# Mixing a batch with three fp32r products of high and low parts in place of one plain fp32 product

**Profiler page.** One profiled execution on the slowest core, in us unless ns is written; L12 is line 12 of the kernel. 1 busy time (PEld: TensorE's weight loads), 2 busy tenths in 40 slices (PEclk: granted clock), 3 DMA queues, 4 the chain that ended last, 5 costly groups with the idle time before them and its releaser, 6 DMA issues.

```text
span 162.6 us, 3678 instructions
## 1 busy us (share of the span) xinstructions
PE 156.8 (96%) x1268; PEld 154.2 (95%) x1268; DVE 94.6 (58%) x265; ACT 62.6 (38%) x191; POOL 17.2 (11%) x51
## 2 busy tenths in 40 slices
PE   6999899999999999999999999999999999999991
PEld 5689899999999999999999999999999999999990
DVE  3376658787755555556666555555556666555552
ACT  3565446665333323333333333323333333333230
POOL 7901100000000000000000000000000000000000
PEclk9995999999999999999999999999999999999999
DMA  3980321233343433223234433333233331111113
GB/s 74 295 294 10 113 86 72 81 114 129 129 133 129 129 129 121 96 112 123 102 104 129 129 129 129 129 129 127 91 112 121 101 106 55 69 65 65 67 69 131
DMA packets 11584, 18.40 MB, mean 113 GB/s; under 512 B 2287, under 2 KB 2943, under 8 KB 11569
## 3 DMA queue, kind: packets, MB, share of 16 engines
q1 hardware_dynamic: 10864, 18.16, 33.2%
q10 hardware_dynamic: 576, 0.01, 0.2%
q0 software_dynamic: 128, 0.05, 0.1%
HBM read 9.77 MB, written 8.39 MB: 112 GB/s over the span
## 4 chain that ended last, share of the span: by engine, by line
PE 94%; ACT 2%; DVE 1%; issue 1%; POOL 0%; DVEq 0%; POOLq 0%; ACTq 0%
PE pm L384 57%; PE px L368 16%; PE pm L406 5%; PE pz L397 4%; PE pm L463 2%; PE pz L393 2%; PE pq L414 2%; PE pq L384 1%; PE pq L453 1%; PE pm L419 1%; ACT tail_w L593 0%; PE pz L430 0%; ACT yT_h L532 0%; ACT tail_w L590 0%; DVE out_sb L678 0%
## 5 line engine op out<-in xcount | busy, mean ns | idle before, releaser
L384 PE MATMUL pm<-WT_h,yT_h 128*128 128x280 f32 (+1 forms) x248 | 76.2, 307 | 0.5 <-DVE yT_l L633 0.5
L384 PE MATMUL pm<-WT_l,yT_h 128*128 128x280 f32 (+1 forms) x248 | 71.1, 287 | 0.0
L384 PE MATMUL pm<-WT_h,yT_l 128*128 128x280 f32 (+1 forms) x248 | 70.9, 286 | 0.0
L384 PEld LDWEIGHTS pm<-WT_h,yT_h 128*128 128x128 f32 x248 | 46.9, 189 | 0.9 <-DVE yT_l L633 0.7
L384 PEld LDWEIGHTS pm<-WT_l,yT_h 128*128 128x128 f32 x248 | 47.0, 189 | 0.0
L384 PEld LDWEIGHTS pm<-WT_h,yT_l 128*128 128x128 f32 x248 | 46.6, 188 | 0.0
L368 PE MATMUL px<-ablk,x_sb 128*128 (+1 forms) x248 | 33.0, 276 | 0.0
L644 DVE SCALAR_TENSOR_TENSOR small<-wsum_s,aggb_col,pm 128x24 f32<-128x24 f32 x31 | 7.4, 239 | 41.0 <-PE pm L384 41.0
L368 PEld LDWEIGHTS px<-ablk,x_sb 128*128 128x128 f32 x248 | 30.5, 193 | 0.0
L547 ACT ACTIVATE tail_s<-pz 48x128 fp32r<-48x128 f32 x31 | 8.4, 272 | 46.8 <-PE pz L397 46.8
L340 POOL CAST tail_s<-bias_rows 3x128 fp32r (+1 forms) x32 | 9.5, 298 | 132.8 <-PE pm L406 126.5
(11 more groups left out here) (103 smaller groups left out, 118.2 us busy)
## 6 DMA issues: line engine op xcount, KB each, us to landing
x_sb<-in_x_dram SPq DMA_DIRECT2D x32, 256.0 KB, 2.8
out_dram<-out_sb SPq DMA_DIRECT2D x31, 256.0 KB, 2.0
Wb_sb<-in_L_ffn_W_base_dram SPq DMA_DIRECT2D x4, 256.0 KB, 3.7
out_dram<-out_sb SPq DMA_DIRECT2D x2, 128.0 KB, 1.8
W_sb<-in_L_cond_W_dram SPq DMA_DIRECT2D x2, 64.0 KB, 2.5
cond_sb<-in_cond_dram SPq DMA_DIRECT2D x1, 64.0 KB, 2.2
bias_rows<-aggb_hl SPq DMA_DIRECT2D x3, 16.0 KB, 2.4
b_col<-in_L_cond_b_dram ACTq DMA_DIRECT2D x2, 0.5 KB, 2.5
```

The lines of the kernel that those rows point to most:

```text
L384: last = pe.matmul(pm_of(g, j)[:, half, 0:COLS[half]], s[:, j % YBUFS, k, :], w[:, k, half, 0:COLS[half]], start=(k == 0 and n == 0), stop ...
```

**Starting point.**

- median time: 164.45 us (164.4 to 164.54)
- the profiled execution: its time, its span: 164.38 us, 162.6 us
- TensorE (PE) busy: 156.8 us, 96%
- VectorE (DVE), ScalarE (ACT), GpSimd (POOL) busy: 58%, 38%, 11%
- chain that ended last: PE 94%, of it the mix on px (L368) 16%
- granted TensorE clock, mean: 0.989 of full speed
- one tile in the steady loop: 4.43 us
- VectorE and ScalarE busy, 40 to 60 us: 11.70 us and 6.92 us of 20
- first mix starts, third mix (tile 2) starts: 15.28 us, 20.04 us
- block-diagonal build of the first 8 tiles on VectorE: 11.58 to 13.84 us
- first bias rows copied by GpSimd: 19.18 us

**Reference program.**

```python
# x (128, 32, 512), cond_128 (128, 128), everything float32
h = gelu(cond @ W0 + b0); h = gelu(h @ W1 + b1)
att = softmax(h @ W2 + b2)                              # (128, 8)
agg_w = einsum('bk,koi->boi', att, weight[..., 0])      # (128, 32, 32), one matrix for each batch
agg_b = att @ bias_k
y = einsum('boi,bih->boh', agg_w, x) + agg_b[:, :, None]   # the mix: (128, 32, 512)
result = einsum('bsd,od->bso', y, W_base) + b_base         # 512 x 512
ax = einsum('bsd,rd->bsr', y, A_w)                         # R = 16
probs = softmax(einsum('bsd,ed->bse', y, router_w))        # E = 8
mixed = einsum('bseq,bse->bsq', einsum('bsr,erq->bseq', ax, cores), probs)
out = x + result + 2.0 * einsum('bsr,or->bso', mixed, B_w)
```

**Change tried.** x_sb and ablk are each split into an fp32r copy (x_h, a_h) and an fp32r remainder (x_l, a_l). Each of the four mixing products of a tile becomes three: x_h with a_h, x_h with a_l, x_l with a_h. ScalarE makes x_h and VectorE x_l, in two buffers, one tile ahead of the mix. GpSimd makes a_h and a_l for tiles 0 and 1 before the loop, for tiles 2 to 7 after the bias rows of tile 0, and for tiles 8 to 31 after those of tile 4.

```diff
--- before.py
+++ after.py
@@ -117,6 +117,10 @@
         tail_w = sb("tail_w", [P, O], F32R)
 
         x_sb = sb("x_sb", [P, GROUP, D])
+        x_h = sb("x_h", [P, 2, D], F32R)
+        x_l = sb("x_l", [P, 2, D], F32R)
+        a_h = sb("a_h", [P, TILES, SPT, CH], F32R)
+        a_l = sb("a_l", [P, TILES, SPT, CH], F32R)
         yT_h = sb("yT_h", [P, YBUFS, DC, P], F32R)
         yT_l = sb("yT_l", [P, YBUFS, DC, P], F32R)
         small = sb("small", [P, SM])
@@ -193,6 +197,7 @@
         zT_ps, zT_ok = sem("zT_ps"), sem("zT_ok")
         mT_ps, mT_h_ok, mT_l_ok = sem("mT_ps"), sem("mT_h_ok"), sem("mT_l_ok")
         brow_ok = sem("brow_ok")
+        x_h_ok, x_l_ok, a_h_ok, a_l_ok = sem("x_h_ok"), sem("x_l_ok"), sem("a_h_ok"), sem("a_l_ok")
 
         tail_ps = [sem("tail_ps0"), sem("tail_ps1")]
         final_ok = [sem("final_ok0"), sem("final_ok1")]
@@ -330,7 +335,6 @@
             pool.tensor_copy(core6[:], cores_sb[:].unsqueeze(1).to_broadcast([P, COPIES, R])).then_inc(core6_ok, 1)
             pool.wait_ge(bw3_ok, 1)
             pool.wait_ge(core6_ok, 1)
-            pool.wait_ge(rows_back, 16 * 3)
 
             def bias_rows_of(g, j):
                 m = tile_of(g, j)
@@ -340,11 +344,30 @@
                 pool.tensor_copy(tail_s[BIAS:BIAS + NBIAS, par, :],
                                  bias_rows[BIAS:BIAS + NBIAS, bass.ds(m * P, P)]).then_inc(brow_ok, 1)
 
-            for j in range(GROUP):
-                bias_rows_of(0, j)
-            with pool.Fori(1, GROUPS) as g:
-                for j in range(GROUP):
-                    bias_rows_of(g, j)
+            def weight_parts(n, t0, t1):
+
+                pool.tensor_copy(a_h[:, t0:t1], ablk[:, t0:t1]).then_inc(a_h_ok, 1)
+                pool.wait_ge(a_h_ok, n + 1)
+                pool.tensor_tensor(a_l[:, t0:t1], ablk[:, t0:t1], a_h[:, t0:t1].bitcast(F32),
+                                   ALU.subtract).then_inc(a_l_ok, 1)
+                pool.wait_ge(a_l_ok, n + 1)
+
+            def step(g, j):
+                bias_rows_of(g, j)
+                if is_tile(g, j, 0):
+                    pool.wait_ge(brow_ok, 1)
+                    weight_parts(1, 2, HEAD)
+                if is_tile(g, j, SPT):
+                    pool.wait_ge(ablk_a, 1 + SPT)
+                    pool.wait_ge(ablk_d, 1 + SPT)
+                    pool.wait_ge(brow_ok, 1 + SPT)
+                    weight_parts(2, HEAD, TILES)
+
+            pool.wait_ge(ablk_a, 1)
+            pool.wait_ge(ablk_d, 1)
+            weight_parts(0, 0, 2)
+            pool.wait_ge(rows_back, 16 * 3)
+            run(pool, step)
 
 
 
@@ -354,19 +377,24 @@
             def mix(g, j):
 
                 t = tile_of(g, j)
-                pe.wait_ge(ld_x[j], 16 * (g + 1))
+                if first(g, j):
+                    pe.wait_ge(a_l_ok, 1)
+                if is_tile(g, j, 2):
+                    pe.wait_ge(a_l_ok, 2)
                 if is_tile(g, j, HEAD):
-                    pe.wait_ge(ablk_a, 1 + SPT)
-                    pe.wait_ge(ablk_d, 1 + SPT)
+                    pe.wait_ge(a_l_ok, 3)
+                pe.wait_ge(x_l_ok, t + 1)
                 if not is_tile(g, j, 1):
                     wait_past(pe, yT_l_ok, t - 1)
                 if is_tile(g, j, 1):
                     pe.wait_ge(aggb_l_ok, 1)
                     pe.wait_ge(aggb_col_ok, SPT)
-                moving = ablk[:, bass.ds(t, 1), :, :].rearrange("p t s o -> p (t s o)")
                 for k in range(DC):
-                    last = pe.matmul(yT_bank(g, j)[:, k * P:(k + 1) * P], x_sb[:, j, k * P:(k + 1) * P], moving,
-                                     start=True, stop=True)
+                    for n, (x_part, a_part) in enumerate(((x_h, a_h), (x_h, a_l), (x_l, a_h))):
+                        last = pe.matmul(yT_bank(g, j)[:, k * P:(k + 1) * P],
+                                         x_part[:, j % 2, k * P:(k + 1) * P],
+                                         a_part[:, bass.ds(t, 1), :, :].rearrange("p t s o -> p (t s o)"),
+                                         start=(n == 0), stop=(n == 2))
                 last.then_inc(yT_ps, 1)
 
             def product(g, j, half, k0=0, k1=DC):
@@ -532,6 +560,11 @@
                 act.activation(yT_h[:, j % YBUFS].rearrange("p c t -> p (c t)"), yT_bank(g, j),
                                ACT.Copy).then_inc(yT_h_ok, 1)
 
+            def high_x(g, j):
+                act.wait_ge(ld_x[j], 16 * (g + 1))
+                wait_past(act, yT_ps, tile_of(g, j) - 1)
+                act.activation(x_h[:, j % 2, :], x_sb[:, j, :], ACT.Copy).then_inc(x_h_ok, 1)
+
             def exps(g, j):
                 act.wait_ge(nmax_ok, tile_of(g, j) + 1)
                 act.activation(eprob[:], small[:, R:SM], ACT.Exp, bias=nmax[:, 0:1],
@@ -581,6 +614,8 @@
                            ACT.Copy).then_inc(arT_h_ok, 1)
             high_w(2)
             high_w(3)
+            high_x(0, 0)
+            high_x(0, 1)
             act.wait_ge(ablk_zero_d, 1)
             act.wait_ge(agg_ps, 1)
             block_diagonal(0, HEAD)
@@ -592,6 +627,7 @@
             act.wait_ge(ld_bb, 16)
             act.activation(tail_w[BASE:BASE + NBASE, :], bb_rows[BASE:BASE + NBASE, :], ACT.Copy).then_inc(bb_h_ok, 1)
             high_yT(0, 0)
+            high_x(0, 2)
             high_yT(0, 1)
 
             def low_rank_weights():
@@ -606,6 +642,8 @@
                     high_mT(*r)
                 exps(g, j)
                 high_yT(*ahead(g, j, 2))
+                if real(*ahead(g, j, 3)):
+                    high_x(*ahead(g, j, 3))
                 if first(g, j):
                     low_rank_weights()
                     act.wait_ge(ablk_zero_p, TILES // HEAD - 1)
@@ -636,6 +674,10 @@
                 dve.wait_ge(yT_h_ok, tile_of(g, j) + 1)
                 low(yT_l[:, j % YBUFS].rearrange("p c t -> p (c t)"), yT_bank(g, j),
                     yT_h[:, j % YBUFS].rearrange("p c t -> p (c t)")).then_inc(yT_l_ok, 1)
+
+            def low_x(g, j):
+                dve.wait_ge(x_h_ok, tile_of(g, j) + 1)
+                low(x_l[:, j % 2, :], x_sb[:, j, :], x_h[:, j % 2, :]).then_inc(x_l_ok, 1)
 
             def small_columns(g, j):
                 m = tile_of(g, j)
@@ -715,6 +757,8 @@
                 WT_h[:, :, 0, OH:OH + SM]).then_inc(arT_l_ok, 1)
             low_w(2)
             low_w(3)
+            low_x(0, 0)
+            low_x(0, 1)
             dve.wait_ge(ablk_zero_d, 1)
             dve.wait_ge(agg_ps, 1)
             block_diagonal(0, HEAD)
@@ -736,6 +780,7 @@
             dve.wait_ge(wsum_h_ok, 1)
             low(tail_w[BIAS:BIAS + 1, :].rearrange("p (h o) -> p h o", h=2), sums[BIAS:BIAS + 1, :, 0:OH],
                 tail_w[BIAS:BIAS + 1, :].rearrange("p (h o) -> p h o", h=2)).then_inc(wsum_l_ok, 1)
+            low_x(0, 2)
             low_yT(0, 1)
             dve.wait_ge(bb_h_ok, 1)
             low(tail_w[BASE:BASE + 1, :], bb_rows[BASE:BASE + 1, :], tail_w[BASE:BASE + 1, :]).then_inc(bb_l_ok, 1)
@@ -758,6 +803,8 @@
                 if real(*r):
                     final(*r)
                 low_yT(*ahead(g, j, 2))
+                if real(*ahead(g, j, 3)):
+                    low_x(*ahead(g, j, 3))
                 if first(g, j):
                     low_rank_weights()
                     dve.wait_ge(ablk_zero_p, TILES // HEAD - 1)
```

**Estimate beforehand.** The prediction took TensorE to bound the kernel, busy 96% of the span with 94% of the chain. It summed 164.45 + 14 (mix products) + 3 (longer start) = 181.5 us, range 175 to 223.

**Outcome.** Change in run time: +15.9%.

The changed kernel took 192.08 us (median of 10 runs, 188.81 to 196.72) against 164.49 us before (10 runs): 1.159 times the time, 95% interval 1.153 to 1.165. The profiled execution took 190.67 us, its span is 188.9 us.

The account below looks back on a forecast made before the run.

Parts of the forecast that it names:

- The price of a short fp32r product: Mix in every tile: each product 0.11 us, bound by its stationary load; 0.44 us more per tile, 14 us over 32 tiles.
- The two rivals on the price: Mix: loads hide, 0.06 us a product, 162 us (faster: 0.06); or 0.22 us a product, about 222 us (no own chance).
- The work of VectorE and ScalarE in the loop: Steady loop: x splits take about 0.6 us each per tile on VectorE and ScalarE and fit into their idle time.
- The start, forecast at 3 us: Start: weight splits of tiles 2 to 7, x splits ahead of block-diagonal build, tile 5's bias rows held up; 3 us added.
- GpSimd's rate: GpSimd's copy and subtraction of weights: about 1.1 columns per ns, from clearing; some 2 us for tiles 2 to 7.
- The wait forecast before the mix of tile 2: Start: GpSimd's copy and subtraction, some 2 us, follow bias rows that came at 19.2 us; that mix started at 20.0.

**Why the prediction was right in its direction and range, and its start 9 us too short.**

The change made the kernel 27.6 us slower by the medians of all executions (192.08 against 164.49 us), and 26.3 us by the spans of the two profiled ones (188.9 against 162.6 us), which the parts below explain. The profiled execution took 190.7 us, and the runs below are set against that; the forecast was 181.5 us. The main cause, shown by experiment: a mix is now twelve fp32r products of 128 moving columns, each costing 0.111 us because it loads 128 stationary columns, where four plain fp32 products were eight passes at the same 0.111 us. That is 0.45 us in each of 32 tiles, 14.4 us. The rest, some 12 us, lies in the tiles up to 8, where TensorE came to wait for GpSimd's splits of the weights and for a VectorE instruction that GpSimd held: 3.8 us up to the transpose of z in the first tile, and 8.0 us at one GpSimd subtraction ahead of tile 8.

- **The price of a short fp32r product.** The prediction took 0.11 us, bound by the stationary load, from the spacing of two plain loads with 32 moving columns between them, and 0.44 us more per tile. Right: the step of the steady loop went from 4.43 to 4.88 us. With the moving columns of eight of the twelve products halved the step stayed at 4.87 us (one run, 192.3 us); with their stationary columns halved it fell to 4.45 us and the time to 177.5 us. The Trainium skill, page "TensorE: Matmul & The Clock Gate", section "LDWEIGHTS (loading the stationary operand)", puts a load at the number of its columns divided by 1.2, in ns: 107 ns for 128 and 53 for 64. The spacing of the products agrees, with 111 ns and about 60; the row of a single load is longer (191 and 140 ns), and the two rows differ by 51 ns.
- **The two rivals on the price.** Had the loads hidden, a product would have cost 0.06 us and the kernel would have been a little faster; had a short fp32r product cost as much as a whole plain one, 0.22 us, the time would have been 222 us. Neither happened. The wide upper end of the range was there for the second. It wasn't needed for it, and that it also covered the longer start was luck.
- **The work of VectorE and ScalarE in the loop.** It was forecast to fit their idle time. Right: with all splits made but the plain product kept, the step was 4.43 us, as before the change.
- **The start, forecast at 3 us: the term that was mis-sized.** It came to about 12 us (176.6 us with the plain product and all splits, against 164.5). By the transposes of z, one in each tile, 3.8 us of it lie up to tile 0 and 8.0 us between tiles 5 and 6.
- **The first part, 3.8 us.** The path was named rightly: bias rows, then GpSimd's copy and subtraction of the weights of tiles 2 to 7, then the mix of tile 2. Its sizes were too small. The bias rows were taken at their old 19.2 us and came at 20.73, for a good part because VectorE's first x splits stood ahead of its block-diagonal build, which started at 12.93 us in place of 11.58. Copy and subtraction were put at some 2 us (by the rate used, 1.1 columns per ns, 2 x 768 columns are 1.4 us) and were done 3.4 us after the bias rows began, at 24.13 us; the mix began at 24.65 in place of 20.04.
- **GpSimd's rate.** It was taken from clearing memory, for copy and subtraction alike. The copy of 3072 columns kept it (2.75 us); the subtraction took 6.70 us, 0.46 columns per ns.
- **The second part, 8.0 us.** The prediction saw only the bias rows of tile 5 held up by these 3072 columns. What it left out: the low parts themselves came late for the mix of tile 8 (58.71 us), and VectorE's subtraction for the same mix was held, 5.94 us instead of 0.68, until 0.54 us after GpSimd was done. TensorE stood 4.46 us, and its granted clock was 0.50 for the 6.0 us behind that.
- **What each of these is worth.** GpSimd's work cut into three parts of 8 tiles gave 4.9 us back (185.8 us). With the weights of tiles 8 and 9 made early, so that they were not late, but the long subtraction kept, only 1.6 us came back (189.1 us), and TensorE waited 2.9 us for another VectorE result that was held 4.78 us. With TensorE kept busy through the same wait the clock behind it stayed at full speed, tile 6 took 10.34 us instead of 12.91, and the time was 2.2 us shorter.
- **The wait forecast before the mix of tile 2** isn't to be seen in the changed kernel's profiled execution, because its clock was at 0.50 from 17.5 to 24.2 us and its work lasted until the weights were there. With the plain product put back the clock was at 1.00 there, and the wait appeared: 2.86 us, with the mix starting at 23.97 us. So the slow clock mostly took the place of the wait. What starts it stays open: the kernel before has such a stretch too, at 12.3 to 15.3 us, with no long gap ahead of it.

**What to carry to other kernels.**

Before a product is cut into more products with fewer columns, count stationary loads, not moving columns: in four-byte types a 128-column load came every 0.11 us, while a 256-column product took 0.12 us; products of 128 and of 64 moving columns both cost the load's 0.11 us, and here three short fp32r products replace a plain fp32 one at 1.5 times the price. Move preparatory work to GpSimd in parts that are short against one step of the loop, and price each part by its own operation. Look at which VectorE instructions have two inputs in SBUF: in these traces they are the ones that a long GpSimd instruction held. And before a slow clock is charged with half of its stretch, look at what else the next instruction was waiting for.

**What the runs showed of the hardware.**

- A GpSimd instruction that reads SBUF held VectorE instructions with two SBUF inputs until its end (5.94 us instead of 0.68; 4.78 instead of 0.35 for z, and 1.82 for z beside a GpSimd copy), and did not hold those with one input in PSUM (0.69 and 0.68 us beside it). The Trainium skill, page "SBUF — State Buffer", section "Who interferes with whom", states this as an exclusive lock on a shared port pair, for VectorE instructions with two SBUF inputs against GpSimd instructions that read SBUF; these rows agree, in both directions: GpSimd's copy of 192 columns took 0.84 us instead of 0.34 beside VectorE's first x splits.
- A subtraction of 128x3072 on GpSimd took 6.70 us and a cast of the same 2.75 us, 2.2 and 0.9 ns for each column.
- The wait that a row names isn't always the one that ended last: the mix of tile 8 started 0.10 us after VectorE's x_l and 0.64 us after the GpSimd result that its row names.
